# Attention tower kernel: value products at a lag of five steps in place of four

## The chip, the cores and the metric

The kernel runs on one core of a Trainium2 chip. Its engines work side by side and meet through semaphores: TensorE (PE) multiplies matrices and writes to PSUM, VectorE (DVE) and ScalarE (ACT) work element by element, GpSimd (POOL) does elementwise work from SBUF, and SyncE (SP) issues transfers. The metric is the device time of one execution in microseconds (us), taken as the median of several runs; less is better.

## The reference

The program makes 2048 tokens of 512 values in 8 sequences of 256, runs one attention block with 16 heads of 32 values and differential scores, and then a mixture of 64 experts. Only the attention is touched. Cut to what matters:

```python
q, k, v = jnp.split(x @ w_qkv.T, 3, axis=-1)          # then 16 heads of 32, rotated
q1, q2 = jnp.split(q, 2, axis=-1); k1, k2 = jnp.split(k, 2, axis=-1)
def sdpa(qh, kh):
    p = jax.nn.softmax(einsum('bhqd,bhkd->bhqk', qh, kh) * scaler + add_mask, axis=-1)
    return einsum('bhqk,bhkd->bhqd', p, v)
out = sdpa(q1, k1) - lam * sdpa(q2, k2)
# out is normalised per 512 values (mean and variance) and scaled
```

Since both softmaxes meet the same values, the kernel mixes the two first (`D` = exp of the first minus a weight times exp of the second), multiplies by the values once, and divides by the first softmax's sum at the end.

## The kernel before, in words

The attention stage (`attention_phase`) goes through 8 batches of 256 tokens. A batch has 16 steps (`HEAD_PAIRS`), each for one pair of heads and one half of the 128-row query blocks: steps 0 to 7 are the first half (`u` = 0), steps 8 to 15 the second. A step's work is spread over later steps by fixed lags, and each engine has its own function `slot(c, par, j)`, which `walk` calls for every step. The order on every engine is thus written out by hand. No planner sets it; a loop (`Fori`) turns once for two batches, at step 7.

On TensorE, step `j` does in this order: a projection chunk for the next batch, if the table `PLAN` has one there; the scores of `j` into `pS` (L671, L676); in every second step the value products of four heads (`values_of`, L691) from the transposed `DT`, into `pOT`, which holds a whole half; more chunks (L653 for values, L656 for queries and keys); the transposes of the mixed block `D` of step `j - 3` into `pT` (L712, lag `LAG_T`); once in a half the four transposes of the copied half `OT` into `pO` (L720, lag `LAG`, which falls in steps 5 and 13); and the chunks left.

VectorE, step `j`: the negated row maxima of step `j` (L529, two of them), the reciprocal and the mix weight of the step before (L541, L547), its two blocks `D` (L552), and now and then a rotation of a projected block (L525, at the ends of steps 1, 4, 9 and 12). In the step of `LAG` also the half's product with the reciprocals, `y` (L560), and its statistics (L565); one step later the aggregate (L571) and its copy (L573).

ScalarE, step `j`: four exponentials from `pS` with their sums (L607), the copy of `pT` to `DT` (L616) for the transposes of `j - 3`, and once in a half the copy of `pOT` to `OT` (L623, a step after the last value products). In steps 7 and 15 the copy of a projected value block to `Vb` comes first, and in step 15 the copy of the batch's input ahead of it.

The waits that matter: scores of `j` wait for the exponentials of `j - 2`; transposes wait for `D` and for the `DT` copy before them, since `pT` has one buffer; value products wait for their `DT` copy, and the first of a half for the `OT` copy of the half before, since `pOT` has one buffer as well; the transposes of `OT` wait for its copy; VectorE's product waits for them. In the drawn code `half_done(c, par, j, lag)` tells whether the step `lag` back was the last of a half.

Of the kernel before, what the change touches and what calls it, by code (L numbers as in the profile page):

```python
# [12 lines left out]
ACT = mybir.ActivationFunctionType  # L13
# [344 lines left out]
HEADS, HD = 16, 32  # L358
# [3 lines left out]
def attention_phase(nc, hT, y, tok_mv, wq, wq_loaded, w_qkv, rope_in, parts, lambdas, consts):  # L362
    with ExitStack() as ctx:
# [15 lines left out]
        OT = sb("OT", [P, LEN])  # L379
# [10 lines left out]
        pOT = pb("pOT", [P, LEN])  # L390
# [9 lines left out]
        s_t, s_dt, s_pv, s_ot, s_back, s_y = (sem(n) for n in ("mixed_t", "mixed_t_evac", "pv", "pv_evac", "pv_back", "y"))  # L400
# [31 lines left out]
        def half_done(c, par, j, lag):  # L432

            done = behind(c, par, j, lag)
            if done and done[2] % HALF == HALF - 1:
                return done[0], done[2] // HALF, done[0] * 2 + done[2] // HALF
            return None
# [14 lines left out]
        with nc.Block() as block:  # L452
# [49 lines left out]
            @block.vector  # L502
            def _(dve):
                V_ = nc.vector
                V_.tensor_scalar(maskb[:, 0], cst("before"), -1.0, None, ALU.add).then_inc(setup, 1)
                V_.tensor_copy(maskb[:, 1], cst("before")).then_inc(setup, 1)
                V_.tensor_copy(identb[:], cst("ident")).then_inc(setup, 1)
                dve.wait_ge(lam_loaded, 64)
                V_.tensor_tensor(lamw[:], lam[:, 0:2], lam[:, 2:4], ALU.mult).then_inc(setup, 1)
                dve.wait_ge(setup, 4)  # L510
                V_.reduce_sum(lams[:, 0:2], lamw[:], AX.X).then_inc(setup, 1)
                dve.wait_ge(setup, 6)
                V_.tensor_tensor(lams[:, 2:3], lams[:, 1:2], lams[:, 0:1], ALU.subtract).then_inc(setup, 1)
                dve.wait_ge(setup, 7)
                V_.tensor_scalar(lams[:, 3:4], lams[:, 2:3], -INIT_LAMBDA, None, ALU.add).then_inc(setup, 1)
                dve.wait_ge(setup, 8)
                dve.sem_inc(s_d, 4)
                dve.sem_inc(s_y, 1)

                def rope(b, t, x, bank=None):  # L520
                    r = b * 4 + (2 * t + x)
                    dve.wait_ge(s_qkv, b * 6 + (3 * t + x + 1) if bank is None else AHEAD.index((t, x)) + 1)
                    dve.wait_ge(s_split, r * 2)
                    src = (pq[:] if bank is None else bank).rearrange("p (s n) -> p s n", s=2)
                    V_.tensor_tensor(mul[:], bc(src, 1, 2), bc(tables[:, 2 * x:2 * x + 2], 2, 2), ALU.mult).then_inc(s_rm, 1)  # L525

                def negmax_of(m, j, g):
                    dve.wait_ge(s_scores, m * 2 + (g + 1))
                    V_.tensor_reduce(negmax[:, j % 2, g], pS[:, j % 2, g], AX.X, ALU.max, negate=True).then_inc(s_max, 1)  # L529

                def slot(c, par, j):
                    now, last = behind(c, par, j, 0), behind(c, par, j, 1)
                    after = pieces(DVE_PIECES, c, j)[END]
                    if now:
                        negmax_of(now[3], j, 0)
                    if last:
                        _, _, jl, ml = last
                        u, h = divmod(2 * jl, HEADS)
                        l2 = jl % 2
                        dve.wait_ge(s_exp, ml * 2 + 6)  # L540
                        V_.reciprocal(recips[:, u, h:h + 2], sums[:, l2]).then_inc(s_small, 1)  # L541
                    if now:
                        negmax_of(now[3], j, 1)
                    if last:

                        dve.wait_ge(s_small, ml * 2 + 1)
                        V_.scalar_tensor_tensor(mixw[:, l2], sums[:, l2, :, 0], lams[:, 3:4], recips[:, u, h:h + 2, 1],  # L547
                                                ALU.mult, ALU.mult).then_inc(s_small, 1)
                        dve.wait_ge(s_small, ml * 2 + 2)
                        dve.wait_ge(s_t, ml + 1)  # L550
                        for g in range(2):
                            V_.scalar_tensor_tensor(D[:, jl % 4, g], E[:, l2, g, 1], mixw[:, l2, g:g + 1], E[:, l2, g, 0],  # L552
                                                    ALU.mult, ALU.add).then_inc(s_d, 1)
                    for p in after:
                        rope(c + 1, *p[1:])
                    done = half_done(c, par, j, LAG)
                    if done:
                        cd, u, n = done
                        dve.wait_ge(s_back, n + 1)
                        V_.tensor_tensor(y[:, bass.ds(cd * 2 + u, 1)].rearrange("p o (h d) -> p (o h) d", d=HD),  # L560
                                         pO[:].rearrange("p (h d) -> p h d", d=HD),
                                         bc(recips[:, u, :, 0], 2, HD), ALU.mult).then_inc(s_y, 1)
                        dve.wait_ge(s_y, n + 2)
                        dve.sem_inc(passed_v, 1)
                        V_.bn_stats(bna[:], y[:, bass.ds(n, 1)].rearrange("p o n -> p (o n)")).then_inc(s_bn, 1)  # L565
                    done = half_done(c, par, j, LAG + 1)
                    if done:
                        n = done[2]
                        dve.wait_ge(s_bn, n + 1)
                        dve.sem_inc(passed_v, 1)  # L570
                        V_.bn_aggr(mva[:], bna[:]).then_inc(s_mv, 1)  # L571
                        dve.wait_ge(s_mv, n * 2 + 1)
                        V_.tensor_copy(tok_mv[:, bass.ds(n, 1)].rearrange("p o a -> p (o a)"), mva[:]).then_inc(s_mv, 1)  # L573

                dve.wait_ge(tables_loaded, 16)
                for t in range(2):
                    for x in range(2):
                        rope(0, t, x, first_bank(t, x))
                walk(V_, slot)

            @block.scalar
            def _(act):
                A_ = nc.scalar
# [8 lines left out]
                def values(b, t, par, bank=None):  # L592
                    act.wait_ge(s_qkv, b * 6 + (3 * t + 3) if bank is None else AHEAD.index((t, 2)) + 1)
                    A_.activation(Vb[:, par, t], (pq[:] if bank is None else bank), ACT.Copy).then_inc(s_v, 1)

                def slot(c, par, j):
                    now, turned = behind(c, par, j, 0), behind(c, par, j, LAG_T)
                    if j == HEAD_PAIRS - 1 and not (isinstance(c, int) and c >= BATCH - 2):
                        take(c + 2)
                    for p in pieces(ACT_PIECES, c, j)[START]:  # L600
                        values(c + 1, p[1], 1 - par)
                    if now:
                        for g in range(2):
                            act.wait_ge(s_max, now[3] * 2 + (g + 1))
                            act.wait_ge(s_d, now[3] * 2 + (g + 1))
                            for s in range(2):
                                ins = A_.activation(E[:, j % 2, g, s], pS[:, j % 2, g, s], ACT.Exp,  # L607
                                                    bias=negmax[:, j % 2, g, s:s + 1], accum_out=sums[:, j % 2, g, s:s + 1])
                            ins.then_inc(s_exp, 1)
                    if turned:  # L610
                        ct, _, jt, mt = turned
                        quad = ct * (HEAD_PAIRS // 2) + jt // 2
                        act.wait_ge(s_t, mt + 5)
                        act.wait_ge(s_pv, quad + 1)
                        first = jt % 2 * 2
                        A_.activation(DT[:, jt // 2 % 2, first:first + 2], pT[:], ACT.Copy).then_inc(s_dt, 1)  # L616
                    done = half_done(c, par, j, LAG_PV + 1)
                    if done:
                        cd, u, n = done
                        act.wait_ge(s_pv, cd * (HEAD_PAIRS // 2) + (4 * u + 4 + 2))  # L620
                        if not (isinstance(n, int) and n == 0):
                            act.wait_ge(s_back, n)
                        A_.activation(OT[:], pOT[:], ACT.Copy).then_inc(s_ot, 1)  # L623

                take(0)
                for t in range(2):
# [121 lines left out]
    return order.reshape(-1)  # L748


LAG_T, LAG_PV, LAG, PEEL, HEAD_PAIRS = 3, 4, 6, 7, HEADS
QUAD, HALF = 4, HEADS // 2
STACKED = 16 * 16
START, MID, END = 0, 1, 2
# [1007 lines left out]
```

## Time and profile before

| what | value |
|---|---|
| median of 3 runs | 1503.8 us |
| lowest, highest run | 1491.55, 1508.77 us |
| profiled execution | 1500.95 us |
| its span, first to last instruction | 1498.6 us |
| mean granted clock of TensorE, share of full | 0.918 |
| busy over the span: PE, DVE, ACT, POOL | 81%, 62%, 47%, 37% |

A row of the list of waits names the engine and line that stood idle, what released it, how long in all, how often, and the longest. A row of the order of time gives the start and the duration of one instruction or of several that follow one another, and in brackets how long the engine had been idle before. A time at TensorE is that of its array; weight loads beside it are rows of their own (PEld), and both ends are modelled. The granted clock is a share of TensorE's full speed. L12 is line 12 of the kernel.

### The profile page before, as it was taken

Reading aid. Unit: us, or ns where it says so; the run is one execution under the profiler, and the core shown is the slowest. Engines: PE = TensorE matmul, PEld = TensorE weight load, DVE = VectorE, ACT = ScalarE, POOL = GpSimd, SP = SyncE. Lnnn points to the kernel's source line nnn. Section 1 sums busy time; section 2 is a strip of 40 time slices with the busy share of each in tenths; the row PEclk is TensorE's granted clock in tenths of the full one; section 3 lists DMA queues with packets and bytes.
Section 4 is the critical chain, followed back from the end, with each engine's and each line's share of the span. In section 5 each row is a group of like instructions: output and inputs, shape, how many; then the busy total and the mean of one; then the engine's idle time right before and its main releaser. Section 6 shows DMA issues by size and latency. Waiting matters only on the chain. (4 is left out here: it accounts for less than half of the span.)

```text
span 1498.6 us, 31586 instructions
## 1 busy us (share of the span) xinstructions
PE 1208.7 (81%) x7526; PEld 844.8 (56%) x7527; DVE 924.0 (62%) x2207; ACT 706.4 (47%) x2129; POOL 555.3 (37%) x573
## 2 busy tenths in 40 slices
PE   0164678888888888767999579999999999997565
PEld 0154445555655565444666357777777777775222
DVE  7996158776886888753888723333333333333687
ACT  3275057666775777744554123333333333332333
POOL 0396322221222122001111156666666666665000
PEclk9977889998998999658999789999999999998798
DMA  4001584555554556202000077787777767774995
GB/s 104 1 0 46 124 150 90 113 115 106 94 117 94 116 102 128 42 19 73 32 25 32 18 248 247 265 267 246 265 267 261 238 230 238 265 252 155 398 400 211
DMA packets 77553, 231.98 MB, mean 155 GB/s; under 512 B 15440, under 2 KB 16337, under 8 KB 75154
## 3 DMA queue, kind: packets, MB, share of 16 engines
q1 hardware_dynamic: 50642, 152.58, 37.3%
q0 software_dynamic: 26816, 78.29, 15.6%
q8 instruction: 41, 0.67, 0.2%
q14 instruction: 54, 0.44, 0.1%
HBM read 245.68 MB, written 68.22 MB: 209 GB/s over the span
## 5 line engine op out<-in xcount | busy, mean ns | idle before, releaser
L1529 PE MATMUL d_pG<-d_W,d_XT 128*128 x1280 | 303.6, 380 | 0.0
L607 ACT ACTIVATE b_E<-b_pS,b_negmax 128x256 f32<-128x256 f32 x512 | 235.6, 474 | 137.8 <-DVE b_negmax L529 137.2
L1529 PEld LDWEIGHTS d_pG<-d_W,d_XT 128*128 128x128 f32 x1280 | 231.3, 191 | 25.1 <-issue 0.2
L1359 DVE SCALAR_TENSOR_TENSOR d_inter<-d_ex,d_pG 128x128 f32<-128x128 f32 x160 | 46.0, 288 | 309.4 <-ACT d_ex L1480 309.4
L529 DVE TENSOR_REDUCE b_negmax<-b_pS 128x2 f32<-128x512 f32 x256 | 172.4, 674 | 83.5 <-PE b_pS L676 77.0
L1398 POOL DMA_INDIRECT d_X<-h,d_sourcec x168 | 163.1, 971 | 118.0 <-DVE d_Y L1367 84.2
L1407 POOL DMA_INDIRECT choices<-d_Y,d_destc x160 | 162.7, 1017 | 58.7 <-issue 52.0
L1543 PE MATMUL d_pY<-d_W,d_interT 128*128 x320 | 164.5, 596 | 2.3 <-issue 1.8
L490 POOL TENSOR_TENSOR b_mul<-b_mul 128x256 f32<-128x256 f32 x32 | 23.2, 726 | 329.3 <-DVE b_mul L525 329.3
L1480 ACT ACTIVATE d_ex<-d_pG 128x128 f32<-128x128 f32 x160 | 44.3, 277 | 181.9 <-PE d_pG L1529 181.9
L552 DVE SCALAR_TENSOR_TENSOR b_D<-b_E,b_mixw 128x256 f32<-128x256 f32 x256 | 122.3, 519 | 5.1
L347 PE MATMUL a_ps<-a_prod 128*64 128x64 f32 x1024 | 45.3, 267 | 94.2 <-DVE a_prod L261 94.2
L1475 ACT ACTIVATE d_XT<-d_pX 128x512 f32<-128x512 f32 x161 | 96.1, 597 | 52.6 <-PE d_pX L1520 52.5
L1367 DVE COPY d_Y<-d_pY 128x512 f32<-128x512 f32 x160 | 110.6, 691 | 4.9 <-PE d_pY L1543 4.4
L1520 PEld LDWEIGHTS d_pX<-consts_sb,d_X 128*128 128x128 f32 x644 | 75.9, 142 | 53.3 <-issue 45.4
L607 ACT ACTIVATION_READ_ACCUMULATOR b_E<-b_pS,b_negmax 128x1 f32 x512 | 105.1, 205 | 0.0
L1520 PE MATMUL d_pX<-consts_sb,d_X 128*128 128x128 f32 x644 | 97.6, 275 | 7.2 <-DMA d_X<-h,d_sourcec 7.2
L1682 PE MATMUL e_pA<-e_G,e_diag 128*128 128x512 f32 x128 | 67.2, 675 | 41.8 <-ACT e_diag L1656 27.3
L691 PE MATMUL b_pOT<-b_DT,b_Vb 128*32 128x128 f32 x1024 | 49.1, 314 | 61.9 <-ACT b_OT L623 37.3
L712 PE MATMUL b_pT<-consts_sb,b_D 128*128 128x128 f32 x512 | 92.0, 309 | 7.8 <-ACT b_DT L616 7.8
L347 PEld LDWEIGHTS a_ps<-a_prod 128*64 128x64 f32 x1024 | 42.9, 180 | 96.2 <-DVE a_prod L261 96.2
L1484 ACT ACTIVATE d_interT<-d_pI 128x128 f32<-128x128 f32 x160 | 44.4, 278 | 111.8 <-PE d_pI L1537 111.8
(264 smaller groups left out, 2144.9 us busy)
## 6 DMA issues: line engine op xcount, KB each, us to landing
d_W<-in_w_experts SPq DMA_DIRECT2D x160, 768.0 KB
b_qk<-qk_parts SPq DMA_DIRECT2D x256, 128.0 KB, 4.6
e_G<-choices SPq DMA_DIRECT2D x16, 2048.0 KB, 11.0
qk_parts<-b_split SPq DMA_DIRECT2D x32, 512.0 KB, 3.3
h<-y SPq DMA_DIRECT2D x16, 256.0 KB, 2.0
out<-e_o SPq DMA_DIRECT2D x16, 256.0 KB, 10.1
d_X<-h,d_sourcec POOLq DMA_INDIRECT x168, 4.1
choices<-d_Y,d_destc POOLq DMA_INDIRECT x160, 4.3
```

The costliest lines, as they stand in the source:

```text
L347: ins = nc.tensor.matmul(ps[64 * odd:64 * odd + 64, par, m], V[:, par, part, h], G[:, par, h].rearrange("p a c -> p (a c)"), start=(part = ...
L529: V_.tensor_reduce(negmax[:, j % 2, g], pS[:, j % 2, g], AX.X, ALU.max, negate=True).then_inc(s_max, 1)
L552: V_.scalar_tensor_tensor(D[:, jl % 4, g], E[:, l2, g, 1], mixw[:, l2, g:g + 1], E[:, l2, g, 0], ALU.mult, ALU.add).then_inc(s_d, 1)
L607: ins = A_.activation(E[:, j % 2, g, s], pS[:, j % 2, g, s], ACT.Exp, bias=negmax[:, j % 2, g, s:s + 1], accum_out=sums[:, j % 2, g, s:s + 1])
L712: ins = T_.transpose(pT[:, g, kt], D[:, jm % 4, g, kt * P:(kt + 1) * P], cst("ident"))
L1367: V_.tensor_copy(Y[:, u], pY[:, u % 2]).then_inc(yr, 1)
L1398: G_.indirect_dma_start(X[:, u], None, d["h1"], bass.IndirectOffsetOnAxis(ap=sourcec[:, par, u:u + 1], axis=0)).then_inc(xl[u], 16)
L1407: G_.indirect_dma_start(d["choices"], bass.IndirectOffsetOnAxis(ap=destc[:, par, u:u + 1], axis=0), Y[:, b], None, bounds_check=TOK * TOPK ...
L1475: A_.activation(XT[:, u % 2], pX[:, u % 2], ACT.Copy).then_inc(xte, 1)
L1520: ins = T_.transpose(pX[:, u % 2, j * P:(j + 1) * P], X[:, u, j * P:(j + 1) * P], ident)
L1529: ins = T_.matmul(pG[:, u % 2, 0:2 * INTER], XT[:, u % 2, j * P:(j + 1) * P], W[:, bass.ds(at, 1), j * 2 * INTER:(j + 1) * 2 * INTER].rear ...
L1543: T_.matmul(pY[:, u % 2], interT[:, u % 2], W[:, bass.ds(at, 1), FCH * 2 * INTER:WCOLS].rearrange("p o n -> p (o n)"), start=True, stop=Tr ...
```

## The change

`LAG_PV` goes from 4 to 5: value products stand in even steps in place of odd ones, five steps behind their scores. ScalarE's copy of a finished half is waited for one step later and is written at the begin of that step, in front of its exponentials. VectorE's product and statistics of a half go one step later, from steps 5 and 13 to 6 and 14, where the aggregate and its copy already stood. The transposes of the copied half stay in steps 5 and 13.

```diff
@@ VectorE, slot @@
-                    done = half_done(c, par, j, LAG)
+                    done = half_done(c, par, j, LAG + 1)
                     if done:
                         cd, u, n = done
                         dve.wait_ge(s_back, n + 1)
...
                         V_.bn_stats(bna[:], y[:, bass.ds(n, 1)].rearrange("p o n -> p (o n)")).then_inc(s_bn, 1)
-                    done = half_done(c, par, j, LAG + 1)
-                    if done:
-                        n = done[2]
                         dve.wait_ge(s_bn, n + 1)
                         dve.sem_inc(passed_v, 1)
                         V_.bn_aggr(mva[:], bna[:]).then_inc(s_mv, 1)
@@ ScalarE, slot @@
                         values(c + 1, p[1], 1 - par)
+                    done = half_done(c, par, j, LAG_PV + 1)
+                    if done:
+                        cd, u, n = done
+                        act.wait_ge(s_pv, cd * (HEAD_PAIRS // 2) + (4 * u + 4 + 2))
+                        if not (isinstance(n, int) and n == 0):
+                            act.wait_ge(s_back, n)
+                        A_.activation(OT[:], pOT[:], ACT.Copy).then_inc(s_ot, 1)
                     if now:
...
-                    done = half_done(c, par, j, LAG_PV + 1)
-                    if done:
-                        cd, u, n = done
-                        act.wait_ge(s_pv, cd * (HEAD_PAIRS // 2) + (4 * u + 4 + 2))
-                        if not (isinstance(n, int) and n == 0):
-                            act.wait_ge(s_back, n)
-                        A_.activation(OT[:], pOT[:], ACT.Copy).then_inc(s_ot, 1)
@@ constants @@
-LAG_T, LAG_PV, LAG, PEEL, HEAD_PAIRS = 3, 4, 6, 7, HEADS
+LAG_T, LAG_PV, LAG, PEEL, HEAD_PAIRS = 3, 5, 6, 7, HEADS
```

TensorE's order in step 13 of the loop's first batch, before (`b_pS` scores, `b_pOT` value products, `b_pq` chunks, `b_pT` transposes of `D`, `b_pO` transposes of the copied half):

```order
L671 MATMUL b_pS<-b_maskb,b_identb 128x2x128 x2
L676 MATMUL b_pS<-b_qk 128x256 x4
...
L691 MATMUL b_pOT<-b_DT,b_Vb 32x128 x8
...
L653 MATMUL b_pq<-b_wv,b_hc 128x512
...
L712 MATMUL b_pT<-consts_sb,b_D 128x128 x4
...
L720 MATMUL b_pO<-consts_sb,b_OT 128x128 x4
L653 MATMUL b_pq<-b_wv,b_hc 128x512
```

The same place now, with the scores of step 14 and what follows them (three lines of the file fewer, so L676 is now L673, and so on):

```order
L668 MATMUL b_pS<-b_maskb,b_identb 128x2x128 x2
L673 MATMUL b_pS<-b_qk 128x256 x4
...
L650 MATMUL b_pq<-b_wv,b_hc 128x512
...
L709 MATMUL b_pT<-consts_sb,b_D 128x128 x4
...
L717 MATMUL b_pO<-consts_sb,b_OT 128x128 x4
L650 MATMUL b_pq<-b_wv,b_hc 128x512
...
L668 MATMUL b_pS<-b_maskb,b_identb 128x2x128 x2
L673 MATMUL b_pS<-b_qk 128x256 x4
L688 MATMUL b_pOT<-b_DT,b_Vb 32x128 x8
```

The value products left step 13 and stand behind the scores of step 14; everything else of step 13 keeps its order.

VectorE's order from the blocks `D` of step 13 to the aggregate, before (`y` the product, `b_bna` its statistics, `b_mva` the aggregate):

```order
L552 SCALAR_TENSOR_TENSOR b_D<-b_E,b_mixw 128x256 x2
...
L560 TENSOR_TENSOR y<-b_pO,b_recips 128x512
...
L565 BN_STATS b_bna<-y 128x6
...
L529 TENSOR_REDUCE b_negmax<-b_pS 128x2
...
L541 RECIPROCAL b_recips<-b_sums 128x4
...
L529 TENSOR_REDUCE b_negmax<-b_pS 128x2
L547 SCALAR_TENSOR_TENSOR b_mixw<-b_sums,b_lams,b_recips 128x2
L552 SCALAR_TENSOR_TENSOR b_D<-b_E,b_mixw 128x256 x2
L571 BN_AGGR b_mva<-b_bna 128x2
...
L573 COPY tok_mv<-b_mva 128x2
```

And now:

```order
L552 SCALAR_TENSOR_TENSOR b_D<-b_E,b_mixw 128x256 x2
...
L529 TENSOR_REDUCE b_negmax<-b_pS 128x2
...
L541 RECIPROCAL b_recips<-b_sums 128x4
...
L529 TENSOR_REDUCE b_negmax<-b_pS 128x2
L547 SCALAR_TENSOR_TENSOR b_mixw<-b_sums,b_lams,b_recips 128x2
L552 SCALAR_TENSOR_TENSOR b_D<-b_E,b_mixw 128x256 x2
...
L560 TENSOR_TENSOR y<-b_pO,b_recips 128x512
...
L565 BN_STATS b_bna<-y 128x6
L568 BN_AGGR b_mva<-b_bna 128x2
...
L570 COPY tok_mv<-b_mva 128x2
```

The product and the statistics moved behind the maxima and the blocks `D` of step 14, where the aggregate follows them at once. ScalarE's instructions stand in the same order as before.

## Rows read from the trace of the kernel before

**Rows 1.** The page's head

```profile
span 1498.6 us, 31586 instructions
```

**Rows 2.** Waits, 185 to 670 us: engine, line <- releaser: us, times, longest

```profile
DVE b_negmax L529 <- PE b_pS L676: 77.0, 66, 7.7
...
PE b_pOT L691 <- ACT b_OT L623: 37.3, 15, 2.6
...
DVE y L560 <- PE b_pO L720: 28.1, 15, 8.7
```

**Rows 3.** Order of time, TensorE, batch 5: start, us, instruction, idle before it

```profile
536.64 0.51 PE L676 MATMUL b_pS<-b_qk 64*128 64x256 f32 x4
539.71 0.65 PE L691 MATMUL b_pOT<-b_DT,b_Vb 128*32 128x128 f32 x16 [2.57 <-ACT b_OT L623]
540.28 1.12 PE L653 MATMUL b_pq<-b_wv,b_hc 128*128 128x512 f32 x2
541.25 0.60 PE L712 MATMUL b_pT<-consts_sb,b_D 128*128 128x128 f32 x4
...
542.12 1.02 PE L653 MATMUL b_pq<-b_wv,b_hc 128*128 128x512 f32 x2
542.98 0.38 PE L671 MATMUL b_pS<-b_maskb,b_identb 128*128 128x256 bf16 x2
```

**Rows 4.** Order of time, ScalarE, the same boundary

```profile
538.47 0.60 ACT L616 ACTIVATE b_DT<-b_pT 128x512 f32<-128x512 f32 x1
538.95 0.61 ACT L623 ACTIVATE b_OT<-b_pOT 128x512 f32<-128x512 f32 x1
```

**Rows 5.** Order of time, VectorE, the same boundary

```profile
539.39 0.68 DVE L529 TENSOR_REDUCE b_negmax<-b_pS 128x2 f32<-128x512 f32 x1
...
542.43 0.69 DVE L560 TENSOR_TENSOR y<-b_pO,b_recips 128x512 f32 x1 [0.18 <-PE b_pO L720]
543.27 0.70 DVE L565 BATCH_NORM_STATS2 b_bna<-y 128x6 f32 x1 [0.15 <-DVE y L560]
543.88 0.67 DVE L529 TENSOR_REDUCE b_negmax<-b_pS 128x2 f32<-128x512 f32 x1
...
546.18 0.18 DVE L571 BATCH_NORM_AGGREGATE b_mva<-b_bna 128x2 f32<-128x6 f32 x1
546.49 0.17 DVE L573 COPY tok_mv<-b_mva 128x2 f32 x1
546.84 0.69 DVE L529 TENSOR_REDUCE b_negmax<-b_pS 128x2 f32<-128x512 f32 x1 [0.17 <-PE b_pS L676]
...
550.31 0.69 DVE L529 TENSOR_REDUCE b_negmax<-b_pS 128x2 f32<-128x512 f32 x1 [1.08 <-PE b_pS L676]
```

**Rows 6.** Order of time, VectorE, maxima of step 12 of batch 5

```profile
535.94 0.69 DVE L529 TENSOR_REDUCE b_negmax<-b_pS 128x2 f32<-128x512 f32 x1 [1.55 <-PE b_pS L676]
```

**Rows 7.** TensorE by stretch: us, busy (instructions), granted clock, DMA share, GB/s

```profile
300.00:302.00 2.00, 2.00 (x14) 0.50 1.07 135
628.00:652.00 24.00, 19.88 (x136) 0.50 0.01 1
```

**Rows 8.** Order of time, VectorE, the product: last batch, and the drain

```profile
651.58 0.69 DVE L560 TENSOR_TENSOR y<-b_pO,b_recips 128x512 f32<-128x512 f32 x1 [2.09 <-PE b_pO L720]
...
668.30 0.69 DVE L560 TENSOR_TENSOR y<-b_pO,b_recips 128x512 f32<-128x512 f32 x1 [8.65 <-PE b_pO L720]
```

**Rows 9.** Order of time, TensorE, two steps of the last batch

```profile
628.45 1.08 PE L691 MATMUL b_pOT<-b_DT,b_Vb 128*32 128x128 f32 x16 [2.75 <-ACT b_DT L616]
629.46 1.11 PE L712 MATMUL b_pT<-consts_sb,b_D 128*128 128x128 f32 x4
630.37 0.63 PE L671 MATMUL b_pS<-b_maskb,b_identb 128*128 128x256 bf16 x2
...
631.66 1.12 PE L712 MATMUL b_pT<-consts_sb,b_D 128*128 128x128 f32 x4
...
634.96 1.08 PE L691 MATMUL b_pOT<-b_DT,b_Vb 128*32 128x128 f32 x16 [1.03 <-ACT b_DT L616]
```

## The prediction

> **What bounds the kernel now.** I read the whole span first, then the list of waits inside the attention stage, then the order of time through one boundary between two halves of a batch, and last the stretches at half clock. Batches, and the 16 steps of each, are counted from 0.
>
> The span is 1498.6 us [rows 1]. The profiled execution took 1500.95 us in all, 2.35 us more than its span, and lies 2.85 us under the median of 1503.8 us of the three runs shown (1491.55 to 1508.77). The stage that the change touches runs from about 187 to 670 us; nothing of another stage runs in it or is moved, so what it gains or loses the end gains or loses.
>
> In the stage no engine is full. The list of waits [rows 2] shows a ring: VectorE's row maxima wait 77.0 us for the scores, and TensorE waits 37.3 us in 15 places, 2.5 us each, before the value products, for ScalarE's copy of the finished half (`b_OT`). VectorE's product of a half (`y`) waits 28.1 us in 15 places for TensorE's transposes of that copy. The middle of batch 5 shows one such place. TensorE has run ahead and ends the scores of step 13 at 537.15 [rows 3]. Next in its order are value products that overwrite the half's accumulator, and the copy of that half stands behind ScalarE's exponentials of step 12: it ends at 539.56 [rows 4]. TensorE stands still for 2.57 us. Behind it wait a projection chunk, the transposes of `D`, those of the copy, another chunk, and the scores of step 14, which begin at 542.98. VectorE's maxima of step 13 began at 539.39, those of step 14 at 543.88 [rows 5]: 4.49 us for this step. Where nothing is late and no product stands in it a step is 2.3 us of VectorE's work (543.88 to 546.18).
>
> **The change, part by part.** No instruction is added or removed; ScalarE's order stays as it is, since the end of step 12 and the start of step 13 are the same place in it. SP's and POOL's queues are untouched and no transfer is moved. What moves is on TensorE and VectorE.
>
> *1. The value products, from odd to even steps.* In step 13 TensorE now has no value products. From row differences [rows 3]: values 0.57 us, first chunk 0.97, the transposes of `D` and those of the copy 0.87 together, half each, second chunk 0.86. The chunk runs from 537.15 to 538.1. The transposes need the `D` copy that ScalarE ends at 539.07 [rows 4]: 539.1 to 539.55. Those of the half need the copy that ends at 539.56; TensorE started 0.15 after it before, so 539.7 to 540.15; the chunk ends at 541.0, and the scores of step 14 begin there, 2.0 us earlier than 542.98. The products of the next half begin in step 14, when the copy has long been made.
>
> *2. VectorE takes only part of it.* It would reach the maxima of step 14 when `D` is done: `y` began at 542.43 after 0.18 us of idling, so at 542.25 [rows 5]. The scores are ready by 541.9 (0.90 us after their begin, as before). So step 14 begins 1.6 us earlier. But the product and its statistics now stand behind step 14's `D`: 2.30 (the plain step) + 0.84 (`y`, to the start of the statistics) + 0.84 (statistics and the same gap behind them) + 0.31 (aggregate) + 0.18 (copy) = 4.47 us. Step 15 then begins at 546.74, against 546.84: nearly everything is given back. What is left shows a step later. The maxima of the next batch's step 0 had waited 1.08 us for scores (550.31) [rows 5]; these scores now come over 1.2 us earlier by the same reckoning, so the wait goes. I put **1.1 us** for a boundary.
>
> *3. The long steps.* Steps 3 and 11 hold two chunks of the key projection and, before, value products; the maxima behind wait 1.55 us (535.94) [rows 6]. Steps 4 and 12, which get the 0.57 us of value products, are followed by a rotation on VectorE and have room for them. Between nothing (the transposes then wait for the `D` copy instead) and 0.57 us I take **0.4**, nearer the top, since the wait is three times the work removed.
>
> So 1.5 us for each half, 13 of them in the batches that also project: **19.5 us**.
>
> *4. The clock.* In most boundaries the stall costs more than itself. Right behind the same stall in batch 1, from 300 to 302 us, its granted clock is 0.50 [rows 7], the lower of its two levels (1.2 GHz); the chunks and transposes of the boundary then take up to twice as long and `y` waits for them. From the row of `y` (28.1 us) come off the drain at the end, 8.65, and two boundaries of the last batch at 2.09 [rows 8]: 15.3 us in 13 boundaries, and five of these ran at full clock with 0.18 each. So about **14.4 us** in eight places are owed to the dip. With gaps of 1.0 and 0.15 us (part 1) in place of 2.57 I expect none of these dips. Bounds: 0 (all stay) and 14.4; I take 14.4, because each dip that I found stood right behind this stall or where a loop turns.
>
> *5. The last batch.* It has no projections and runs mostly at half clock (0.50 from 628 to 652) [rows 7]. Two steps take 6.50 us (628.45 to 634.96) [rows 9]: value products 1.01, transposes 0.91, scores 1.29, transposes and scores once more, 5.4 us of work, and about 1.1 us of standing still (1.03 on the row), because the products wait for the `D` copy of the step before. With the lag of five they don't; the wait falls to the transposes, and the products run inside it. Two steps become 5.4 us. 7.5 pairs by 1.1 is **8 us**. Bounds: 0 if another wait takes its place, and 10 if the clock goes to full: VectorE's 2.3 us a step (part 2) and 2.2 us for each of two products give 39 us for 15 steps, against 7.5 times 6.50 now.
>
> The Trainium skill, in "TensorE: Matmul & The Clock Gate", section "The HAM clock gate", says that the default clock is the throttled one and that activity releases it. By that rule a busier last batch would leave the half clock and the sum would have 10 in place of 8; the row's 0.50 through 24 us, with TensorE busy for 83% of it, is why I keep 8 (the rule itself no run has yet shown or denied at this density).
>
> Sum: 19.5 + 14.4 + 8 = 42 us. Against the profiled execution that is 1459; against the median, to which the result is compared, **1462 us**, 2.8% faster.
>
> **The rivals.**
> - *The dips stay* (the gap of 1.0 us and waits elsewhere do the same). For it: the clock's dips come in eight of 13 like places, so the stall alone does not fix them. Against: every dip follows a standstill of 2.5 us. 1503.8 - 27.5 = 1476.
> - *More than forecast*: the last batch at full clock (2 more), and the full 0.57 with an earlier start of later steps in each half (5 more): 1455.
> - *VectorE is the bound in the first seven batches*: the 1.1 and 0.4 vanish, as 1.6 us are shown to be given back in one step, and the dips are hidden in the same queue. Only the last batch gains: 1496. Against it: VectorE idles 77.0 us there for scores.
> - *Slower*: the product in front of step 15 is a new queue without the gain. It lengthens step 14 from 2.96 (543.88 to 546.84) to 4.47 us. If the scores of step 14 come no earlier, because TensorE stands at the transposes of the copy for as long as it stood at the value products, 15 boundaries pay 1.5 us: 22.6, less 8 in the last batch, is 1518. It decides from the point where step 14's scores come less than 1.5 us earlier; I reckon 2.0, with a margin of half a microsecond, so this is not far off.
> - *It does not do what it says*: the order of instructions shows that it does, so no chance.
>
> **Numbers.** Forecast 0.60, dips stay 0.17, more 0.10, VectorE the bound 0.07, slower 0.06. The range goes from 1446 (the better case, less 9 of the 12 us by which the lowest run lies under the median) to 1480 (the dips stay, with a little less in the halves); it leaves out the last two cases and the tails of the first three. A measurement of this kernel can tell about 1% (15 us) from no change: faster 0.87, same 0.07, slower 0.06.
>
> **What would show it.** (a) TensorE's 37.3 us for `b_OT` before the value products gone, with at most 0.2 us for each transpose of the copy; (b) maxima of step 13 to step 14 in about 2.9 us everywhere, step 14 to 15 in about 4.5; (c) the 28.1 us of `y` down to the drain at the end; (d) the waits of 1.55 in front of steps 4 and 12 near 1.1; (e) granted clock 1.0 from batch 1 to 6, save where a loop turns; (f) two steps of the last batch in 5.4 us. The forecast is wrong if (b) shows 4.5 after 4.5, or if (e) has dips in new places.

## The result and the profile after

The changed kernel took 1480.69 us in the median of four runs (1478.64 to 1486.38), the kernel before 1506.28 us beside it; the ratio is 0.986, with a 95% interval of 0.982 to 0.990. A second comparison (`ref_after`, below) gave 0.987 (0.983 to 0.991); one of the 15 runs of the kernel before there took 3522.72 us at a granted clock of 0.379, and the ratios here compare fast runs alone. So the change is 1.4% faster by ratio (25.6 us by these two medians), half of the 2.8% that was forecast, and the time lies 0.7 us over the top of the range.

The page's head answers to [rows 1]:

```profile
span 1476.3 us, 31583 instructions
```

The profiled execution took 1478.64 us, 22.3 us less than the one before (1500.95). The attention stage accounts for it: from its first row maxima to its last it took 468.8 us before (186.87 to 655.62) and takes 446.7 us now (188.13 to 634.80).

The list of waits of the changed kernel, for the attention stage (engine and line, what released it, us in all, times, longest):

```profile
DVE b_negmax L529 <- PE b_pS L673: 73.1, 52, 7.4
...
PE b_pq L650 <- DVE b_mul L525: 25.1, 14, 1.9
...
DVE y L560 <- PE b_pO L717: 7.4, 1, 7.4
```

The wait for `b_OT` before the value products, 37.3 us in [rows 2], is gone from the list, and `y` waits in the drain alone (7.4 us). In their place stands a row that [rows 2] did not have: the first value chunk (L650) waits for VectorE's rotation (`b_mul`, L525), 25.1 us in 14 places. The batch that answers to [rows 3] shows where. TensorE, in order of time:

```profile
524.62 0.51 PE L673 MATMUL b_pS<-b_qk 64*128 64x256 f32 x4
526.94 1.13 PE L650 MATMUL b_pq<-b_wv,b_hc 128*128 128x512 f32 x2 [1.81 <-DVE b_mul L525]
527.90 0.60 PE L709 MATMUL b_pT<-consts_sb,b_D 128*128 128x128 f32 x4
528.34 0.60 PE L717 MATMUL b_pO<-consts_sb,b_OT 128*128 128x128 f32 x4
528.77 1.02 PE L650 MATMUL b_pq<-b_wv,b_hc 128*128 128x512 f32 x2
529.63 0.38 PE L668 MATMUL b_pS<-b_maskb,b_identb 128*128 128x256 bf16 x2
```

And VectorE, for the same boundary, which answers to [rows 5]:

```profile
525.66 1.22 DVE L525 TENSOR_TENSOR b_mul<-b_pq,b_tables 128x1024 f32<-128x1024 f32 x1
526.80 0.68 DVE L529 TENSOR_REDUCE b_negmax<-b_pS 128x2 f32<-128x512 f32 x1
...
530.48 0.69 DVE L529 TENSOR_REDUCE b_negmax<-b_pS 128x2 f32<-128x512 f32 x1 [0.83 <-PE b_pS L673]
...
532.80 0.68 DVE L560 TENSOR_TENSOR y<-b_pO,b_recips 128x512 f32 x1
533.63 0.70 DVE L565 BATCH_NORM_STATS2 b_bna<-y 128x6 f32 x1 [0.15 <-DVE y L560]
534.48 0.18 DVE L568 BATCH_NORM_AGGREGATE b_mva<-b_bna 128x2 f32<-128x6 f32 x1
534.79 0.17 DVE L570 COPY tok_mv<-b_mva 128x2 f32 x1
534.92 0.69 DVE L529 TENSOR_REDUCE b_negmax<-b_pS 128x2 f32<-128x512 f32 x1
...
537.24 0.69 DVE L529 TENSOR_REDUCE b_negmax<-b_pS 128x2 f32<-128x512 f32 x1
...
540.52 0.69 DVE L529 TENSOR_REDUCE b_negmax<-b_pS 128x2 f32<-128x512 f32 x1 [0.80 <-PE b_pS L673]
```

TensorE ends the scores of step 13 at 525.13 and then stands still for 1.81 us, until the rotation that started at 525.66 has read the projection's PSUM bank. The chunk starts at 526.94, the scores of step 14 at 529.63. VectorE waits 0.83 us for them; its maxima of step 13 to those of step 14 take 3.68 us. They took 4.49 in [rows 5]; 2.9 was forecast. Step 14, with the product, its statistics, the aggregate and the copy, takes 4.44 us (4.5 was forecast), and the next step 0 follows after 2.32 us without the 1.08 us of waiting.

### The profile page after: what moved, and what is told of

Read it like the earlier page. It is cut to its first block and busy times, and to the rows that moved or that the text cites. A ratio compares the mean times of both kernels' runs of the same rounds, so it can differ in the third digit from the quotient of the medians.

```text
span 1476.3 us, 31583 instructions
## 1 busy us (share of the span) xinstructions
PE 1186.8 (80%) x7526; PEld 833.1 (56%) x7527; DVE 924.1 (63%) x2207; ACT 704.3 (48%) x2129; POOL 555.2 (38%) x573
## 3 DMA queue, kind: packets, MB, share of 16 engines
q0 software_dynamic: 26816, 78.29, 15.6%
## 5 line engine op out<-in xcount | busy, mean ns | idle before, releaser
L490 POOL TENSOR_TENSOR b_mul<-b_mul 128x256 f32<-128x256 f32 x32 | 23.2, 724 | 315.1 <-DVE b_mul L525 315.1
L709 PE MATMUL b_pT<-consts_sb,b_D 128*128 128x128 f32 x512 | 86.4, 294 | 37.5 <-ACT b_DT L620 33.5
L709 PEld LDWEIGHTS b_pT<-consts_sb,b_D 128*128 128x128 f32 x512 | 62.0, 149 | 74.8 <-DVE b_D L552 41.4
```

Source lines behind the costliest of these rows:

```text
L709: ins = T_.transpose(pT[:, g, kt], D[:, jm % 4, g, kt * P:(kt + 1) * P], cst("ident"))
```

## The experiments

In this table "undisturbed batch" is the time between the first row maxima of two batches in the profile, for a batch with projections and without a dip of the clock or a turn of the loop; "step 13" is from the maxima of step 13 to those of step 14 where the clock is full; "dips" counts how many of the 13 boundaries in batches with projections took 0.8 us or more longer than that. Each ratio is to the kernel before, run on the same chip beside it; its median was 1499.1 to 1506.3 us in these comparisons, so small differences between two medians of the table are better read from the ratios.

| kernel | median us | ratio to before (95%) | undisturbed batch | step 13 | dips | last batch, 15 steps |
|---|---|---|---|---|---|---|
| before | 1503.8 | 1 | 54.87 | 4.49 | 8 | 51.60 |
| changed | 1480.7 | 0.986 (0.982, 0.990) | 53.75 | 3.68 | 5 | 42.17 |
| ref_after | 1481.8 | 0.987 (0.983, 0.991) | 53.75 | 3.68 | 3 | 43.58 |
| lag_only | 1479.3 | 0.986 (0.982, 0.989) | 53.96 | 4.22 | 5 | 39.31 |
| product_only | 1516.1 | 1.010 (1.008, 1.013) | none | 4.45 | 7 | 50.66 |
| rotation_first | 1476.2 | 0.983 (0.980, 0.987) | 53.75 | 2.77 | 0 | 43.66 |
| chunks_last | 1468.8 | 0.978 (0.974, 0.982) | 53.01 | 3.31 | 0 | 41.26 |
| chunk_to_next | 1467.9 | 0.977 (0.973, 0.981) | 52.44 | 2.78 | 0 | 43.65 |
| before_filled | 1486.6 | 0.990 (0.986, 0.994) | 54.86 | 4.50 | 0 | 49.67 |
| after_filled | 1474.7 | 0.982 (0.978, 0.986) | 53.77 | 3.68 | 0 | 43.42 |
| lag_chunk_next | 1470.7 | 0.981 (0.977, 0.984) | 53.97 | 4.23 | 0 | 38.95 |
| lag_chunks_last | 1471.0 | 0.981 (0.978, 0.984) | 53.97 | 4.23 | 0 | 39.91 |
| before_chunk_next | 1495.9 | 0.998 (0.995, 1.000) | none | 4.23 | 11 | 48.70 |
| product_by_batch | 1466.0 | 0.977 (0.975, 0.979) | 52.45 | 2.78 | 0 | 42.23 |

Two theories stood against each other. A, the bank: the first value chunk of steps 5 and 13 must wait for the rotation that reads the same PSUM bank, so the scores behind it come later than I had reckoned. B, the queue: the product that VectorE now does in front of step 15 gives the gain back. A third question was what the dips of the clock cost, and what brings them.

### The changed kernel again

> The changed kernel itself, for the comparison on the same chip: 1.0 to 1.8% faster than before (some 1478 to 1487 us against 1504 to 1506).

1481.8 us, ratio 0.987. It had three dips where the first profile had five.

### The longer lag alone

```diff
 VectorE, slot (from the changed kernel)
-                    done = half_done(c, par, j, LAG + 1)
+                    done = half_done(c, par, j, LAG)        # product, statistics
...
+                    done = half_done(c, par, j, LAG + 1)    # aggregate, copy
```

> The changed kernel with VectorE's product and statistics back in steps 5 and 13, so only the value products and their copy are a step later. Theory A (bank): in steps 5 and 13 the first chunk of the value projection waits for VectorE's rotation of the same PSUM bank, and that, not the product, sets when the scores of the next step come. Then the product fills VectorE's idle time of 0.83 us before step 14 and delays ScalarE's copies by about 0.6 us: maxima 13 to 14 in 4.4 us, 14 to 15 in 3.0, and the kernel 5 to 9 us slower than the changed one, still 15 us or more faster than before. Theory B (queue): the product in front of step 15 is what gives the gain back; then this kernel is about 0.8 us a boundary, 12 us in all, faster than the changed one.

1479.3 us: neither. It is as fast as the changed kernel (0.986 and 0.986 or 0.987), where A said 5 to 9 us slower and B 12 us faster. Steps 13 and 14 take 4.22 and 3.04 us at full clock (4.4 and 3.0 expected by A), and the next step's wait for scores comes back, so the undisturbed batch is 0.2 us longer. What A had left out is the last batch, 39.3 us in place of 42 to 44. The product's place is worth next to nothing while the chunk waits, and the second edit of the change neither helps nor hurts here, as far as intervals of 0.4% can tell. VectorE in order of time, a boundary of this kernel with a dip:

```profile
534.22 0.69 DVE L560 TENSOR_TENSOR y<-b_pO,b_recips 128x512 f32 x1 [1.11 <-PE b_pO L720]
535.06 0.69 DVE L565 BATCH_NORM_STATS2 b_bna<-y 128x6 f32 x1 [0.15 <-DVE y L560]
535.67 0.67 DVE L529 TENSOR_REDUCE b_negmax<-b_pS 128x2 f32<-128x512 f32 x1
...
539.20 0.69 DVE L529 TENSOR_REDUCE b_negmax<-b_pS 128x2 f32<-128x512 f32 x1 [0.74 <-PE b_pS L676]
```

`y` waits 1.11 us for TensorE, and every later maximum with it. The changed kernel has no such wait in a dip, since by step 14 the transposes are long done.

### The later product alone

```diff
 VectorE, slot (from the kernel before)
-                    done = half_done(c, par, j, LAG)
+                    done = half_done(c, par, j, LAG + 1)    # product, statistics
```

> The kernel before with only VectorE's product and statistics a step later (steps 6 and 14). TensorE's 2.57 us before the value products stay. Theory A (bank): the scores of step 14 come when they came, step 14 grows from 2.96 to 4.45 us and 1.1 us of that is taken from the wait in front of the next step 0: 0 to 8 us slower than before. Theory B (queue): all of 1.5 us in 15 boundaries counts, 22 us slower.

1516.1 us, ratio 1.010 (1.008 to 1.013): 1% slower, 15.6 us by the ratio, between the 0 to 8 of A and the 22 of B. The profiled execution is a short one (1510.26 us) and shows 7.7 us of it in the attention stage (468.8 to 476.4); where the rest goes is not shown. TensorE's standstill is as it was:

```profile
392.63 0.64 PE L688 MATMUL b_pOT<-b_DT,b_Vb 128*32 128x128 f32 x16 [2.57 <-ACT b_OT L620]
```

Steps 13 and 14 take 4.45 and 4.46 us where they took 4.49 and 2.96, and the steps behind get back most but not all of it. This is the slower rival of the prediction, made real: the product late, the scores not early. It needs the longer lag beside it to cost nothing.

### The rotation ahead of the blocks `D`

```diff
 VectorE, slot (from the changed kernel)
+                    for p in after if j in (4, 12) else ():
+                        rope(c + 1, *p[1:])
                     if last:                                # mix weight, D
...
-                    for p in after:
+                    for p in after if j not in (4, 12) else ():
                         rope(c + 1, *p[1:])
```

> The changed kernel, with VectorE's rotation of steps 4 and 12 ahead of the two blocks D in place of behind them (same work, 1.2 us earlier for the bank). Theory A (bank): the first chunk of steps 5 and 13 starts about 1 us earlier, the wait of 1.8 us before it becomes about 0.8, maxima 13 to 14 in 2.9 us in place of 3.68, and 13 boundaries times 0.8 is 10 us, with fewer dips of the clock (up to 8 us more): 10 to 18 us faster than the changed kernel. Theory B (queue): step 14 still ends in 4.45 and VectorE takes it back; at most 3 us.

1476.2 us, 0.983: some 5 us faster than the changed kernel (`ref_after`), with intervals that overlap, and not for the reason given. The wait before the chunk did shrink, from 1.81 to 0.76 us, and step 13 is down from 3.68 to 2.77. TensorE in order of time:

```profile
521.67 1.13 PE L652 MATMUL b_pq<-b_wv,b_hc 128*128 128x512 f32 x2 [0.76 <-DVE b_mul L525]
```

But the undisturbed batch is 53.75 us, to the hundredth what it was. VectorE and GpSimd show what took the 0.91 us:

```profile
520.40 1.22 DVE L525 TENSOR_TENSOR b_mul<-b_pq,b_tables 128x1024 f32<-128x1024 f32 x1
521.53 0.21 DVE L549 SCALAR_TENSOR_TENSOR b_mixw<-b_sums,b_lams,b_recips 128x2 f32<-128x2 f32 x1
521.78 1.79 DVE L554 SCALAR_TENSOR_TENSOR b_D<-b_E,b_mixw 128x256 f32<-128x256 f32 x2
523.49 0.68 DVE L529 TENSOR_REDUCE b_negmax<-b_pS 128x2 f32<-128x512 f32 x1
...
526.27 0.69 DVE L529 TENSOR_REDUCE b_negmax<-b_pS 128x2 f32<-128x512 f32 x1
```

```profile
521.69 0.73 POOL L490 TENSOR_TENSOR b_mul<-b_mul 128x256 f32<-128x256 f32 x1 [4.91 <-DVE b_mul L525]
...
524.14 1.27 POOL L498 TENSOR_TENSOR b_split<-b_mul,b_split 128x512 fp32r<-128x512 f32 x1
```

GpSimd starts its share of the rotation (L490) as soon as VectorE has done its own, and works until 525.41. The two blocks `D` of this step now run beside it. They take 1.79 us together, against 0.88 for the pair in the changed kernel's step 12, where nothing of GpSimd ran beside it, and the mix weight of the next step 0.68 against 0.21 to 0.33. Step 12 is 0.91 us longer (4.36 in place of 3.45). The Trainium skill, "GPSIMD Engine Reference", section "Specifications", says that GpSimd shares its SBUF interfaces with VectorE and collides with its instructions that have two SBUF inputs; the trace agrees, since `D` (two inputs in SBUF) doubles, while the row maxima, which read PSUM alone, take 0.65 to 0.69 us beside GpSimd's work as without it. What did fall is the clock's dips: none in this profile, where the three of `ref_after` took 4.9 us.

### The value chunks behind the transposes

```diff
 PLAN (from the changed kernel)
-    chunks=(..., (16, 17, 19, 20), ..., (40, 41, 43, 44)),
+    chunks=(..., (17, 17, 19, 20), ..., (41, 41, 43, 44)),
```

> The changed kernel with both chunks of the value projection at the end of steps 5 and 13, behind the two groups of transposes (same work, other order). Theory A (bank): the transposes run while the rotation still holds the bank; the scores of step 14 come 0.2 to 0.3 us earlier: 3 us faster than the changed kernel, and a shorter standstill. Theory B (queue): nothing.

1468.8 us, 0.978. Faster by 13 us than `ref_after`, where A said 3 and B nothing. Step 13 takes 3.31 us in place of 3.68, so A's part was right in kind and 0.37 in place of 0.25 in size, twice a batch 0.74 (53.75 to 53.01). Of the rest, 4.9 us are the three dips of `ref_after`, of which none is left, and 2.3 us the last batch (43.58 to 41.26).

### One value chunk a step later

```diff
 PLAN (from the changed kernel)
-    chunks=(..., (16, 17, 19, 20), ..., (40, 41, 43, 44)),
+    chunks=(..., (17, 19, 19, 20), ..., (41, 43, 43, 44)),
```

> The changed kernel with the first chunk behind the transposes of steps 5 and 13 and the second in the step after. Theory A (bank): scores of step 14 come 1.1 us earlier, VectorE is then the bound at 2.9 us for step 13, 13 times 0.8 is 10 us, up to 18 with fewer dips of the clock. Theory B (queue): step 14 stays at 4.45 and the scores of step 15, behind one more chunk, come late: same or slower.

1467.9 us, 0.977, 14 us under `ref_after`: as A said. TensorE in order of time:

```profile
517.55 0.63 PE L709 MATMUL b_pT<-consts_sb,b_D 128*128 128x128 f32 x4 [1.51 <-ACT b_DT L620]
518.01 0.60 PE L717 MATMUL b_pO<-consts_sb,b_OT 128*128 128x128 f32 x4
518.45 1.02 PE L650 MATMUL b_pq<-b_wv,b_hc 128*128 128x512 f32 x2
519.31 0.38 PE L668 MATMUL b_pS<-b_maskb,b_identb 128*128 128x256 bf16 x2
```

The wait for `b_mul` is gone. TensorE now waits 1.51 us for the `D` copy, transposes, does one chunk, and begins the scores of step 14 4.09 us after those of step 13 (515.22 to 519.31); in the changed kernel it was 5.32 us (524.31 to 529.63). VectorE is the bound at 2.78 us for step 13: this is the step as the prediction had worked it out (2.9). Even so the undisturbed batch gained 1.3 us by it and not twice 0.9, since step 15 grows from 2.32 to 2.53 us and the step 0 behind it from 3.27 to 3.59.

### The standstill filled

```diff
 TensorE, slot (from the kernel before: 16; from the changed one: 12)
+                    if half_done(c, par, j, LAG):
+                        pe.wait_ge(s_y, half_done(c, par, j, LAG)[2] + 1)
+                        for _ in range(16):
+                            T_.matmul(pO[:, 0:SEQ], identb[:], maskb[:].rearrange("p a b -> p (a b)"), start=True, stop=True, ...)
                     if turned and turned[2] % 2 == 1:
                         values_of(*turned)
```

> The kernel before with 16 small matrix products (identity by mask, 256 columns) put into the standstill in front of the value products of steps 5 and 13; their result is overwritten. Nothing waits for them but TensorE itself. If the dips of the clock cost what I took (14.4 us in eight boundaries) and come from the standstill, steps 13 to 14 and 5 to 6 are 4.5 us everywhere before the last batch and the kernel is about 14 us faster than before. If the dips cost nothing or do not come from it, no change, or a little slower by the added work in the last batch.

1486.6 us, 0.990 (0.986 to 0.994): 15.9 us faster than the kernel before beside it, by work that nobody needs. TensorE in order of time:

```profile
521.55 1.92 PE L705 MATMUL b_pO<-b_maskb,b_identb 128*128 128x256 bf16 x16
524.18 0.65 PE L691 MATMUL b_pOT<-b_DT,b_Vb 128*32 128x128 f32 x16 [0.71 <-ACT b_OT L623]
524.76 1.13 PE L653 MATMUL b_pq<-b_wv,b_hc 128*128 128x512 f32 x2
```

The 16 products take 1.92 us and leave 0.71 of the 2.57 us. All 13 boundaries take 4.40 to 4.50 us, and the batches that had 59.34 and 56.24 us have 54.85 and 54.88. The seven batches with projections shrank by 16.2 us between the two profiles. So the dips did cost about 16 us there, and they did come from this standstill.

> The changed kernel with 12 such products in the standstill of steps 5 and 13 (1.8 us). In its profile five boundaries of 13 took about 5.35 us in place of 3.69, 8 us in all. If those are dips after the remaining standstill, the kernel is 8 us faster than the changed one and the boundaries are all 3.7 us. If not, no change.

1474.7 us, 0.982, against 1481 to 1482 us and 0.986 to 0.987: some 7 us, with intervals that overlap. No boundary is dipped in the profile. It is the size expected (8 us).

### The chunk order with the product early, and on the kernel before

The edits are those of `lag_only` together with `chunk_to_next` and with `chunks_last`, and `chunk_to_next` on the kernel before.

> The changed kernel with VectorE's product back in steps 5 and 13 (as in lag_only) and the value chunks as in chunk_to_next. If the bank wait was the one obstacle, VectorE is the bound through the boundary in either place of the product: maxima 13 to 14 in 4.3 us, 14 to 15 in 2.9, the same as chunk_to_next within 3 us in the first seven batches, and 2 to 4 us less in the last batch, as lag_only had: 1462 to 1468 us. If the place of the product matters by itself, it differs by 6 us or more from chunk_to_next (1467.9).

> As the run before, with both value chunks behind the transposes, as in chunks_last (1468.8 us). Scores of step 14 are ready 0.9 us later than with the second chunk a step later; the product fills that time, so 1462 to 1469 us.

1470.7 and 1471.0 us, both 0.981: by the medians 2 to 3 us slower than with the product late, by the ratios 5 to 6 us, with intervals that overlap, and over the top of both expectations by 2 us or more. The sizes inside are larger, and partly cancel. In an undisturbed batch the two are alike to a hundredth (53.97) and as slow as `lag_only` (53.96): with the product in step 13 VectorE sets 4.23 us whatever TensorE does, and the next maxima wait again (step 15: 3.69 in place of 2.5). The late product is worth 1.5 us a batch in the order of `chunk_to_next`, 1.0 in that of `chunks_last`, and 0.2 with the chunks as they were. The last batch gives 4.7 and 1.4 us back.

> The kernel before with the value chunks as in chunk_to_next: does the order of the chunks give its gain without the longer lag? The products still wait for the half's copy (2.57 us), so the transposes and scores start from 539.7 in the terms of batch 5; one chunk less stands ahead of the scores of step 14, but VectorE with its product is done only 0.2 us earlier than before. Expected 2 to 9 us faster than before, most of it from shorter dips. If the chunks alone do it, 12 us or more.

1495.9 us, ratio 0.998 (0.995 to 1.000): 3.8 us faster by the ratio, in the lower part of the expectation and not clear of noise. Undipped boundaries shrank to 4.23 us, but 11 of 13 are dipped in place of 8:

```profile
587.45 1.08 PE L691 MATMUL b_pOT<-b_DT,b_Vb 128*32 128x128 f32 x16 [2.57 <-ACT b_OT L623]
588.46 1.12 PE L712 MATMUL b_pT<-consts_sb,b_D 128*128 128x128 f32 x4
```

The standstill is the old 2.57 us, and with one chunk less behind it the first work after it, value products at 1.08 us, runs at half clock. Without the longer lag the chunk order gains little.

### Early in the last batch, late elsewhere

```diff
 VectorE, slot (from chunk_to_next)
+                    final = isinstance(c, int) and c == BATCH - 1
-                    done = half_done(c, par, j, LAG + 1)
+                    done = half_done(c, par, j, LAG if final else LAG + 1)
```

> chunk_to_next, with VectorE's product and statistics in steps 6 and 14 for the first seven batches and in steps 5 and 13 in the last. From the profiles, an undisturbed batch with projections took 52.4 us with the product late and 54.0 with it early, and the last batch 43.7 with it late and 39.0 to 39.3 with it early. If both readings hold at once, the kernel is 4 us faster than chunk_to_next (1467.9): 1463 to 1466 us. If the last batch's difference was chance of the clock and not the place of the product, no change.

1466.0 us, 0.977 (0.975 to 0.979): by ratio the same as `chunk_to_next`, by median 1.9 us less, so the 4 us are not there. Its last batch took 42.2 us. The traces split what the reading of 39 against 43.7 us had mixed. At full clock steps 5 and 6 of the last batch take 7.00 us with the product late (2.72 and 4.28) and 6.33 with it early (3.75 and 2.58), so its place is worth about 1.3 us in that batch. The rest goes with the clock: the changed kernel's last batch has the same instructions in the same order in five kernels of the table, and took 41.26 to 43.66 us at a granted clock of 0.92 down to 0.76; the three with the product early had 0.91 to 0.96, this kernel 0.84. Why those three had the higher clock stays open. This kernel and `chunk_to_next` are the fastest here, 2.3% under the kernel before and 1% under the changed one.

## Why the prediction was wrong

**Part 1 failed, at "The chunk runs from 537.15 to 538.1".** I followed TensorE's order and two of its waits, for the `D` copy and the half's copy, and left out the third: the projection has one PSUM bank (`pq`), and the first value chunk of the next block waits until VectorE has rotated the block before, which it does at the end of steps 4 and 12. In the rows before, this wait was hidden under the one for `b_OT`. VectorE before, at the place of [rows 5], just ahead of the maxima at 539.39:

```profile
538.25 1.22 DVE L525 TENSOR_TENSOR b_mul<-b_pq,b_tables 128x1024 f32<-128x1024 f32 x1
```

The rotation ended at 539.47, 0.09 us ahead of the half's copy (539.56). With the lag of five it came out: 1.81 us of the 2.57 stayed, and step 13 fell to 3.68 us, not to 2.9. This was measured three ways: the row of waits (25.1 us in 14 places), `rotation_first`, which moved the wait's end and with it the chunk, and `chunk_to_next`, where without the wait the step took 2.78.

**Part 2** was right in its mechanism. Step 14 took 4.44 us (4.47 worked out), and the 1.08 us before step 0 went. With step 13 0.8 us longer than reckoned, 0.2 us was left of the 1.1 for a boundary in step 13: 0.81 gained in step 13, 1.48 lost in 14, 1.15 gained in 15, 0.28 lost in step 0. A boundary in step 5 ended 0.1 us behind: 0.82 gained, 1.49 lost, 0.70 gained in step 7, where the wait had been shorter, and 0.14 lost in step 8. (By its own terms the working has step 15 begin at 546.72, not 546.74.)

**Part 3** was right: steps 3 and 11 fell from 3.95 to 3.44 us, 0.51 each, where I took 0.4. Since the two boundaries of a batch nearly cancel, this part is nearly all that the halves gained: 1.12 us for a whole undisturbed batch (54.87 to 53.75), 0.56 for a half where 1.5 was forecast: 7.3 us of 19.5.

**Part 4** had the price right and the cure wrong, by the failure of part 1: it took the standstill to shrink to 1.0 and 0.15 us. `before_filled` puts the price at 15.9 us by the medians (9 to 22 by the interval of its ratio; 14.4 reckoned). But with 1.81 us of standstill left, dips came on in three to five boundaries of 13. TensorE of the changed kernel in such a place, in order of time, and its clock (us, busy, granted clock, DMA share, GB/s):

```profile
580.85 2.04 PE L650 MATMUL b_pq<-b_wv,b_hc 128*128 128x512 f32 x2 [1.90 <-DVE b_mul L525]
582.68 1.06 PE L709 MATMUL b_pT<-consts_sb,b_D 128*128 128x128 f32 x4
583.53 0.97 PE L717 MATMUL b_pO<-consts_sb,b_OT 128*128 128x128 f32 x4
584.34 1.02 PE L650 MATMUL b_pq<-b_wv,b_hc 128*128 128x512 f32 x2
```

```profile
582.00:584.00 2.00, 2.00 (x9) 0.50 1.10 145
```

The chunk takes 2.04 us where 526.94 had 1.13. Five of them in this profile exceed 3.68 us by 8.3 us, against 16.2 over 4.49 in eight before: 7.9 us gained of the 14.4. In `ref_after`, the same kernel, three dips took 4.9 us, so how many are left is partly chance.

**Part 5** was right in its size, by a way that it had only as its upper bound: 51.60 to 42.17 us, 9.4 gained for 8, and 8.0 in `ref_after` (43.58). It had kept the half clock; a stretch of the changed kernel's last batch shows most of it gone:

```profile
600.00:616.00 16.00, 9.92 (x109) 0.96 0.01 2
```

```profile
609.78 0.63 PE L709 MATMUL b_pT<-consts_sb,b_D 128*128 128x128 f32 x4 [0.51 <-ACT b_DT L620]
...
612.09 0.63 PE L709 MATMUL b_pT<-consts_sb,b_D 128*128 128x128 f32 x4 [1.02 <-ACT b_DT L620]
...
613.30 0.64 PE L688 MATMUL b_pOT<-b_DT,b_Vb 128*32 128x128 f32 x16
```

The clock is 0.96 here, where 24 us of the last batch had stood at 0.50 [rows 7]; over the whole batch it is 0.88 in place of 0.61 (0.84 in `ref_after`). Waits for the `D` copy remain, 0.51 and 1.02 us, now in front of the transposes; with TensorE's own work done in half the time, most steps take VectorE's 2.3 us. The rule of the Trainium skill that I had put beside this ("TensorE: Matmul & The Clock Gate", "The HAM clock gate": activity releases the throttle) would have given 10. The two profiles, 9.4 and 8.0, don't tell which figure was nearer, and the batch did not get busier by time: TensorE was busy for 75% of it before (38.78 of 52 us) and for 69% now (29.07 of 42). The clock of this batch also differs where nothing in it was changed: in `before_chunk_next`, with the same last batch as the kernel before, it was 0.79, and the batch took 48.70 us. So part of the gain may be luck: what raised the clock is not shown.

The sum then reads 7.3 + 7.9 + 9.4 = 24.6 us, where the stage gained 22.1. About 1.7 us of the difference stand where the loop turns. There VectorE idles for reasons that no row names, and did so longer in this run:

```profile
452.59 0.69 DVE L529 TENSOR_REDUCE b_negmax<-b_pS 128x2 f32<-128x512 f32 x1 [5.32 <-issue]
```

Batches 2 and 4 took 11.7 us more around that place than undisturbed ones; before it was 10.0. Another 1.0 us is missing in batch 6, whose last steps had no wait for scores to lose (53.71 us before, 53.64 now without its dip).

Of the rivals, "the dips stay" (1476) came nearest and was half true; "slower" was found real in `product_only`, and its point of decision was nearer than I had put it: step 14's scores follow those of step 13 after 5.32 us in place of 6.65, so they came 1.3 us earlier and not 2.0. A boundary in step 13 still ends 0.2 us ahead, by the wait that goes in step 15. Of the signs named beforehand (a), (c) and (d) came as said; (b) only in its second half; (e) not; (f) with less than 5.4 us.

## What to carry to other kernels

When a wait is taken away, the work behind it starts at the next wait that was hidden under it: go through every semaphore that each queued instruction names, with the time at which it was granted, before reckoning when that work starts; here a buffer shared by two blocks of a projection held back two thirds of a standstill. Put work whose wait ends sooner in front of work whose buffer comes free later: the order of two chunks was worth another 1% after the change, and before it 0.2%, not clear of noise. A standstill of 1.8 to 2.6 us in dense TensorE work could cost its length again by the clock here, and filling it with products that nobody needs is a cheap way to measure that.

## What the runs showed of the hardware

- The clock after a standstill: with 2.57 us of standstill 7 to 11 of 13 boundaries were dipped (before, product_only, before_chunk_next), with 1.81 us 3 to 5 (changed, ref_after, lag_only), and with 1.51 us none in 65 boundaries (chunks_last, chunk_to_next, lag_chunk_next, lag_chunks_last, product_by_batch), nor with 0.76 us (rotation_first) or 0.71 us (before_filled). The length alone does not decide, since after the same 2.57 us some boundaries had a dip and others none. A dip added 0.8 to 2.9 us to its boundary. Which boundary gets one changed from kernel to kernel.
- Filling the standstill made TensorE's queue longer and the kernel 1% faster.
- VectorE beside GpSimd: the two blocks `D` took 0.88 us alone, 1.23 beside GpSimd's copy (L496), and 1.79 beside its subtraction and addition (L490, L491). Moving an instruction earlier on one engine moved it into another's work, and the gain of 0.91 us was lost to the hundredth.
